# A graph layer's edge loop: six groups a turn with five TensorE lookups instead of eight with six

**Profile.** The page is one execution under the profiler, slowest core; times in us unless marked ns, Lnnn a source line. Parts: engine busy times, 40 slices in busy tenths (PEclk is TensorE's granted clock), DMA queues, the critical chain, the costliest instruction groups (busy, mean ns, idle before and its releaser), DMA issues.

```text
span 1796.0 us, 74403 instructions
## 1 busy us (share of the span) xinstructions
PE 1663.0 (93%) x26166; PEld 1303.4 (73%) x26166; DVE 1426.1 (79%) x3104; ACT 828.1 (46%) x1487; POOL 1329.6 (74%) x1398
## 2 busy tenths in 40 slices
PE   3299999999999999999999999999999999999877
PEld 3277777777777777777777777777777777777666
DVE  7688888888887877777887788788778877878864
ACT  6654445544545444444544444444444444445311
POOL 7677777777777777777777777777777777777762
PEclk9599999999999999999999999999999999999955
DMA  8244444444444444444444444444344344444311
GB/s 203 62 100 99 95 93 95 94 97 93 96 89 87 96 89 87 90 87 90 90 96 88 83 92 89 90 89 92 84 88 97 89 86 90 88 89 90 77 31 37
DMA packets 235015, 161.61 MB, mean 90 GB/s; under 512 B 147253, under 2 KB 210693, under 8 KB 234801
## 3 DMA queue, kind: packets, MB, share of 16 engines
q1 hardware_dynamic: 161940, 76.27, 19.6%
q10 hardware_dynamic: 28970, 62.16, 13.1%
q0 software_dynamic: 44064, 22.65, 10.2%
HBM read 154.05 MB, written 6.77 MB: 90 GB/s over the span
## 4 chain that ended last, share of the span: by engine, by line
POOL 62%; issue 22%; PE 7%; SPq 2%; DVE 2%; DMA 2%; ACT 1%; POOLq 1%; ACTq 0%; DVEq 0%
POOL f_x L566 62%; PE ps L885 2%; PE ps L859 1%; PE ps L940 1%; SPq L496 1%; DMA xr<-in_x 1%; PE ps L866 1%; POOLq L595 1%; DVE q L1125 1%; PE ps L844 1%; ACT q L650 0%; ACT acc L684 0%; ACT f_edge L674 0%; PE ps L867 0%; ACTq L691 0%
## 5 line engine op out<-in xcount | busy, mean ns | idle before, releaser
L566 POOL DMA_INDIRECT f_x<-in_x,f_src x1377 | 1318.3, 957 | 426.9 <-issue 416.4
L885 PE MATMUL ps<-qf,qr 125*128 125x320 bf16 x3720 | 766.0, 299 | 0.0
L1125 DVE TENSOR_TENSOR q<-ps,f_sa 128x1344 f32<-128x1344 f32 (+1 forms) x522 | 605.9, 1202 | 8.2
L885 PE MATMUL ps<-qr 125*128 125x320 bf16 x1860 | 557.5, 300 | 0.0
L885 PEld LDWEIGHTS ps<-qf,qr 125*128 125x128 bf16 x3720 | 353.9, 98 | 132.3
L859 PE MATMUL ps<-q,f_x 128*32 128x84 f32 (+1 forms) x12528 | 356.2, 248 | 66.6 <-DVE q L1125 63.4
L859 PEld LDWEIGHTS ps<-q,f_x 128*32 128x32 f32 x12528 | 275.0, 111 | 156.0 <-DVE q L1125 86.5
L697 ACT ACTIVATE f_th<-f_sc 128x6 f32<-128x6 f32 x261 | 53.4, 204 | 667.7 <-DVE f_sc L1102 667.7
L732 ACT ACTIVATE qr<-q,iota_neg 125x1280 bf16<-125x1280 f16 x186 | 253.5, 1363 | 87.6 <-PE ps L885 50.0
L1098 DVE TENSOR_TENSOR f_prod<-ps,f_x 128x198 f32<-128x198 f32 x261 | 94.5, 362 | 238.1 <-DMA f_x<-in_x,f_src 125.7
L866 PE MATMUL ps<-wz,f_z 128*126 128x32 f32 x2088 | 280.7, 279 | 0.0
(11 more groups left out here) (124 smaller groups left out, 894.6 us busy)
## 6 DMA issues: line engine op xcount, KB each, us to landing
q<-source_places ACTq DMA_DIRECT2D x186, 320.0 KB
f_rows<-edge_relation SPq DMA_DIRECT2D x261, 144.0 KB
f_rhs<-q_table SPq DMA_DIRECT2D x1554, 9.2 KB
f_x<-in_x,f_src POOLq DMA_INDIRECT x1377
f_rows<-edge_window_row SPq DMA_DIRECT2D x261, 48.0 KB
f_src<-in_src_cols SPq DMA_DIRECT2D x254, 3.0 KB, 2.0
q_table<-q SPq DMA_DIRECT2D x5, 643.1 KB
out<-qr SPq DMA_DIRECT2D x5, 280.0 KB
```

Of the source, the lines that this page charges most:

```text
L566: return nc.gpsimd.indirect_dma_start(into, None, table, bass.IndirectOffsetOnAxis(ap=index, axis=0))
L885: last = nc.tensor.matmul(table_ps[o % SUMS], f_hot[:, o % HOTS, t * P:(t + 1) * P], x3[a][:, t * HW:(t + 1) * HW], start=(n == 0), stop=( ...
L1125: nc.vector.tensor_tensor(f_w[:, k % 2, lo:hi, 1:NB + 1, :], vq_ps[k % 2][:, lo:hi, 0:NB].rearrange("p c (b o) -> p c b o", o=1).broadcast ...
```

**Old kernel.**

| | before |
|---|---|
| median of three runs | 1795.27 us |
| the profiled execution | 1797.86 us |
| its span | 1796.0 us |
| TensorE matmul busy | 1663.0 us (93%) |
| VectorE busy | 1426.1 us (79%) |
| GpSimd busy | 1329.6 us (74%) |
| ScalarE busy | 828.1 us (46%) |
| gathers, table matmuls | 1377, 5580 |
| chain that ended last | GpSimd 62%, issue 22%, TensorE 7% |

**Computes.**

```python
x = h[src]; y = h[dst]; c = w_comp[etype]
xb = jnp.einsum('ei,bio->ebo', x, weight)
msg = jnp.einsum('eb,ebo->eo', c, xb)
x_hat = x @ A1_w.T + A1_b
y_hat = y @ A2_w.T + A2_b + rel_emb[etype]
a = jnp.tanh(jax.nn.relu(jnp.sum(x_hat * y_hat, axis=-1) / scale))
nei = jax.ops.segment_sum(a[:, None] * msg, dst, num_segments=N)
last_e = jax.ops.segment_max(jnp.arange(E), dst, num_segments=N)
curr = h[src[last_e]] @ self_loop_weight
h_new = jnp.where((in_deg > 0)[:, None], nei + curr, 0)
out = layernorm(x_in + relu(h_new))
```

**Change tried.** A turn of the loop has six groups instead of eight, and five of them instead of six take their last chunk from TensorE. The 30 matmuls of a table sum are divided anew, 27 in a group and 15 in one; two PSUM banks hold the sums instead of three, and the scattered windows take four banks instead of three, so that a scatter waits for the copy of two groups before. Gathers run six groups ahead, loads of rows three. VectorE picks and reduces at the head of a group instead of around its weights. Ahead of the loop, `f_edge` keeps the turned layout, `accT` is cleared by two DMAs, the first loads are divided otherwise between two queues, and the first subtractions that split the node table are made before the first group.

```diff
-    ZBANK = 4
-    SLOTS = 8
-    RS = 4
+    ZBANK = 3
+    SLOTS = 6
+    RS = 3
...
-    TAKEN = (0, 1, 2, 4, 5, 6)
+    TAKEN = (0, 1, 2, 3, 4)
...
-    CYCLE = 4
+    CYCLE = 6
...
-    SUMS = 3
-    TABLE_PIECES = (((LEAD, 0, 23),), ((LEAD - 1, 23, 30), (LEAD, 0, 15)), ((LEAD - 1, 15, 30), (LEAD, 0, 8)), ((LEAD - 1, 8, 30),))
+    TABLES_EARLY = (((LEAD, 0, 12),), ((LEAD - 1, 15, 30),), ((LEAD - 1, 12, 28),), ((LEAD - 1, 9, 25),), ((LEAD - 1, 6, 22),), ((LEAD - 1, 3, 19),))
+    TABLES_LATE = (((LEAD, 12, 15),), ((LEAD, 0, 12),), ((LEAD - 1, 28, 30), (LEAD, 0, 9)), ((LEAD - 1, 25, 30), (LEAD, 0, 6)),
+                   ((LEAD - 1, 22, 30), (LEAD, 0, 3)), ((LEAD - 1, 19, 30),))
...
-        f_edge = sb("f_edge", [P, 2, NCH], BF16)
-        f_edge_turned = f_edge[:].rearrange("p s (q a) -> p s a q", a=CPP)
+        f_edge = sb("f_edge", [P, 2, CPP, EP], BF16)
...
-        table_ps = [ps[b][:, 0:HW] for b in (3, 6, 7)]
+        table_ps = [ps[6 + k][:, 0:HW] for k in range(HOTS)]
...
-            flat = (k % 2) * FC + c
-            return ps[flat // ZBANK], (flat % ZBANK) * ZC
+            return ps[2 * (k % 2) + c // ZBANK], (c % ZBANK) * ZC
...
-            for k in range(0, RS, 2):
-                load_q(k, k)
+            for k in range(RS):
+                load_q(k, k, HC if k < RS - 1 else FC)
+            sp.wait_ge(last_turned, -(-CPP // LBANK))
+            sp.wait_ge(e_checked, 8)
+            sp.wait_ge(decoded, 13)
+            clear = ROWS // (2 * UW) * (2 * UW)
+            sp.dma_start(accT[:, 0:clear].rearrange("d (r c) -> d r c", c=2 * UW),
+                         zero[HP:HP + D, :].rearrange("d (o c) -> d o c", o=1).broadcast_to([D, clear // (2 * UW), 2 * UW])).then_inc(acc_clear, 16)
+            sp.dma_start(accT[:, clear:ROWS], zero[HP:HP + D, 0:ROWS - clear]).then_inc(acc_clear, 16)
...
-                nc.scalar.copy(f_edge_turned[:, :, n * LBANK:n * LBANK + width, :], turned_ps[n][:, :, 0:width, 0:EP]).then_inc(last_copied, 1)
+                nc.scalar.copy(f_edge[:, :, n * LBANK:n * LBANK + width, :], turned_ps[n][:, :, 0:width, 0:EP]).then_inc(last_copied, 1)
...
-            act.wait_ge(e_stored, 16 * 2 * len(spray(EP)))
-            for lo, hi in ((EW + 1, 3 * EW + 1), (4 * EW + 1, ROWS)):
-                nc.scalar.activation(accT[:, lo:hi], zero[HP:HP + D, 0:1].broadcast_to([D, hi - lo]), ACT.Copy).then_inc(acc_clear, 1)
...
-                if not (peel and k < 1):
-                    pe.wait_ge(z_copied, 2 * g)
                 if not (peel and k < 2):
+                    pe.wait_ge(z_copied, 2 * g - 2)
...
-                    if not (peel and o < SUMS):
-                        pe.wait_ge(picked, m - SUMS + 1)
+                    if not (peel and o < HOTS):
+                        pe.wait_ge(picked, hot_before(m, o) + 1)
...
-                        for ahead, first, stop in TABLE_PIECES[k % CYCLE]:
+                        for ahead, first, stop in TABLES_EARLY[(k + LEAD) % CYCLE]:
+                            if taken(i, k + ahead, peel, end) is not None:
+                                table_sum(i, k + ahead, peel, first, stop)
+                        for ahead, first, stop in TABLES_LATE[(k + LEAD) % CYCLE]:
...
-            for lo, hi in ((0, EW + 1), (3 * EW + 1, 4 * EW + 1)):
-                nc.vector.memset(accT[:, lo:hi], 0.0).then_inc(acc_clear, 1)
-            dve.wait_ge(acc_clear, 4)
...
+            def edge_column(v, i, k):
+
+                first = (k % GPP) * FC
+                return f_edge[:, v, first:first + FC, bass.ds(i * (SLOTS // GPP) + k // GPP, 1)].broadcast_to([P, FC, WIN])
...
-                        chunk_hot(g)
+                        chunk_hot(i, k)
+                        coming = taken(i, k + 1, peel, end) is not None
+                        if coming:
+                            pick(i, k + 1, peel)
+                            choose(i, k + 1, peel)
                         score(g, k, i + k // SLOTS, ahead, LASTC if end and k == groups - 1 else FC - 1 if k in TAKEN and not peel else FC, taken(i, k, peel, end))
-                        coming = taken(i, k + 1, peel, end) is not None
-                        last_weights(g, k, peel and k < 2)
+                        last_weights(i, k, peel and k < 2)
...
-                        if coming:
-                            pick(i, k + 1, peel)
                         weights(g, k)
...
-                        if coming:
-                            choose(i, k + 1, peel)
                         spread(g, k)
-                        if peel and k < 2:
+                        if peel and k == 0:
                             for n in range(SPIECE):
-                                leave_x(n, k)
+                                leave_x(n, 1)
...
+                for n in range(SPIECE):
+                    leave_x(n, 0)
```

More of the change, by code:

```diff
@@ L132, in build @@
     assert SLOTS % RS == 0 and SLOTS % 2 == 0 and 0 < LASTC <= FC and PLACES <= P and KL <= P and R < QP and QW_ROWS >= WIN and N == NPART * NT == GC * NT and E == GC * GN and N % ZB == 0 and NT % QB == 0 and NT % HB == 0
-    assert QROW <= P and SLOTS % 2 == 0 and HSPAN == 2 * NPART * TB and SLOTS <= ENDG <= 2 * SLOTS and NTAKEN % VR == 0 and NTAKEN % HOTS == 0 and NTAKEN % SUMS == 0 and SLOTS % CYCLE == 0 and all(k % CYCLE < 3 for k in TAKEN) and 4 * NTAKEN == 3 * SLOTS and 3 * HT == 30
+    assert QROW <= P and SLOTS % 2 == 0 and HSPAN == 2 * NPART * TB and SLOTS <= ENDG <= 2 * SLOTS and SLOTS == CYCLE and TAKEN == tuple(range(SLOTS - 1)) and 3 * HT == 30
     assert HCOL + GWIN <= 512 and HWCOL + D <= 512 and HW <= 512
-    assert 2 * FC == 3 * ZBANK and 2 * LBANK * EPP <= 1024 and EP <= EPP
+    assert SLOTS % GPP == 0 and FC == 2 * ZBANK and 2 * LBANK * EPP <= 1024 and EP <= EPP
     assert EP <= P and EFULL == EP - 1 and EQ <= EFULL and NT % 2 == 0
@@ L190, in build @@
         f_src = sb("f_src", [P, SLOTS, FC], I32)
-        f_edge = sb("f_edge", [P, 2, NCH], BF16)
-        f_edge_turned = f_edge[:].rearrange("p s (q a) -> p s a q", a=CPP)
-        f_last = f_edge[:, 0, :]
-        f_loc = f_edge[:, 1, :]
+        f_edge = sb("f_edge", [P, 2, CPP, EP], BF16)
         f_s = sb("f_s", [P, FC, WIN], BF16)
@@ L278, in build @@
         ps = [psum(f"ps{i}", [P, 512], F32) for i in range(8)]
-        z_part = [((0, ZBANK), (ZBANK, FC)), ((0, FC - ZBANK), (FC - ZBANK, FC))]
+        z_part = ((0, ZBANK), (ZBANK, FC))
         vq_ps = [ps[4 + k][:, 0:FC * CK].rearrange("p (c k) -> p c k", c=FC) for k in range(2)]
@@ L491, in _, with load_q @@
                                  q3[lo:hi, piece(n)].rearrange("p (b t) a c -> p b (t a c)", t=TB)).then_inc(tables, 16)
-            def load_q(g, k):
-                _, base = nc.values_load_multi_w_load_instructions(bases[0:1, bass.ds(BROW * g, FC)], engines=[mybir.EngineType.SP],
+            def load_q(g, k, chunks):
+                _, base = nc.values_load_multi_w_load_instructions(bases[0:1, bass.ds(BROW * g, chunks)], engines=[mybir.EngineType.SP],
                                                                    skip_runtime_bounds_check_because=IN_RANGE)
-                for c in range(FC):
+                for c in range(chunks):
                     sp.dma_start(f_rhs[QP:KL, k, c].rearrange("n a c -> n (a c)"), q_dram[bass.ds(base[c], QW_ROWS), :]).then_inc(rows_loaded[k], 16)
@@ L534, in turn @@
                         load_rows(g, k % RS)
-                        load_q(g, k % RS)
+                        load_q(g, k % RS, FC)
                         if k < last:
@@ L681, in _ @@
                            rel3[:].rearrange("r (o a) k -> r o (a k)", o=1).broadcast_to([QP, RS * FC, 3 * CK])).then_inc(rel_spread, 1)
-            act.wait_ge(e_stored, 16 * 2 * len(spray(EP)))
-            for lo, hi in ((EW + 1, 3 * EW + 1), (4 * EW + 1, ROWS)):
-                nc.scalar.activation(accT[:, lo:hi], zero[HP:HP + D, 0:1].broadcast_to([D, hi - lo]), ACT.Copy).then_inc(acc_clear, 1)
             act.wait_ge(bases_loaded, 16)
             act.wait_ge(tables, TABLES * 16)
-            for k in range(1, RS, 2):
-                _, base = nc.values_load_multi_w_load_instructions(bases[0:1, bass.ds(BROW * k, FC)], engines=[mybir.EngineType.Activation],
+            for k in range(RS - 1):
+                _, base = nc.values_load_multi_w_load_instructions(bases[0:1, bass.ds(BROW * k + HC, HC)], engines=[mybir.EngineType.Activation],
                                                                    skip_runtime_bounds_check_because=IN_RANGE)
-                for c in range(FC):
-                    act.dma_start(f_rhs[QP:KL, k, c].rearrange("n a c -> n (a c)"), q_dram[bass.ds(base[c], QW_ROWS), :]).then_inc(rows_loaded[k], 16)
+                for c in range(HC):
+                    act.dma_start(f_rhs[QP:KL, k, HC + c].rearrange("n a c -> n (a c)"), q_dram[bass.ds(base[c], QW_ROWS), :]).then_inc(rows_loaded[k], 16)
             act.wait_ge(flag_set, 1)
@@ L702, in copy_z @@
```

(38 more changed lines are left out.)

**Estimate beforehand.** The prediction took TensorE to become the loop's bound at 6.53 us a group, just below GpSimd's old 6.56. Its sum was 1795 - 8 (loop) - 10 (start) + 7 (stalls) = 1784 us; it predicted 1785, between 1765 and 1812.

**After the run.** Change in run time: +1.2%.

The changed kernel takes 1815.71 us, the median of four runs (1813.86 to 1821.72), beside 1795.65 us for the kernel before: a ratio of 1.012, with a 95% interval of 1.0101 to 1.0139. It is 20 us slower. The profiled execution took 1813.86 us, its span is 1811.8 us, so the two profiles differ by 15.8 us.

A forecast was written before the change was run, and what follows sets the result against it.

The forecast's parts named there:

- The bound in the loop: Loop of groups: with 25 table matmuls a group TensorE, at 6.53 us, becomes the bound instead of GpSimd's gathers at 6.46.
- 0.03 below the old pace; over some 250 groups that is 8 us: Whole loop: TensorE's new 6.53 us a group against the gathers' old 6.56 us, a gain of 8 us.
- the 6.18 us that the forecast itself used to price the matmuls: Loop before, where TensorE sets the pace: four groups in 24.73 us; 3.03 us a group is work other than table matmuls.
- The size of the new pace: TensorE's time a group after the change: 3.03 + 25 x 0.140 = 6.53 us.
- VectorE's additional picks do not bind: VectorE in the loop: 5 picks in 6 groups instead of 6 in 8 do not make it the bound.
- The forecast's way to the slower side: Loop: tight handovers among row loads, VectorE and TensorE make a group 6.65 us, 30 us more, about 1814 us; slower 0.21.
- The picks at the head free a table's bank early enough: Head of each group on VectorE: picks there free a table's bank early enough for the split sums; no size given.
- The start: Ahead of the loop: contiguous copy, clearing by DMA and first subtractions moved into VectorE's idleness bring the loop forward about 10 us.
- 7 us for stalls: Three row buffers and six gather slots leave less lead, so stalls once absorbed land on TensorE: 7 us lost.
- The tail: End of the kernel, after the loop's steady pace: nothing counted, 0 us.

**Why the prediction was wrong.**

The forecast was 1785 us (1765 to 1812), faster; measured were 1815.7, slower. The main cause is that TensorE gets 25 table matmuls a group of six chunks instead of 22.5 and becomes the bound of the whole loop, also of its first third, where TensorE had set the pace before too, at fewer matmuls: between groups 6 and 90 a group takes 6.587 us instead of 6.235, which loses 29.6 us. With 3 of the 30 matmuls of each table sum left out and all else kept, the changed kernel took 1777.3 us, 38 less, and was faster than the kernel before. Paces and group times here are read from the starts of VectorE's multiplication of scores, one in each of the 261 groups.

- **The bound in the loop was named rightly.** The forecast said that TensorE would pass GpSimd, and the chain that ended last went from GpSimd with its issue gaps (84% before) to TensorE (82% after).
- **The failed step is "0.03 below the old pace; over some 250 groups that is 8 us".** It held the new pace of TensorE, 6.53 us a group, against 6.56 us, the gathers' pace before, for all groups. But the kernel before ran at that pace only once the gathers' lead was used up. It enters the loop with eight groups gathered, TensorE lags behind them, and until it has caught up it runs at its own speed, the 6.18 us that the forecast itself used to price the matmuls (measured: 6.17 between groups 6 and 60). Between groups 6 and 90 the kernel before took 6.235 us a group and the changed one 6.587, which is 84 x 0.352 = 29.6 us lost; only from group 90 on are they level (6.594 and 6.587). The same by a sum over TensorE's work, as an estimate: in groups 6 to 250 it gets 2.5 x 244 = 610 more table matmuls, 83 us at 0.136, and 16 us of handovers (next point). What the gathers' pace had left it to spare was 160 x (6.594 - 6.18) = 66 us from group 90 on and 30 x (6.349 - 6.18) = 5 us in the 30 groups before. That leaves 28 us, and 29.6 - 1.2 = 28.4 were measured.
- **The size of the new pace was 0.06 us a group too small.** 6.53 was forecast, 6.587 measured. The rest is the handover at the end of a turn. The turn's last table sum releases VectorE's pick, and behind it come the scores and the weights; after the group of only 15 table matmuls TensorE is at the scatter before the weights are, which loses 0.38 us in every turn. With 25 matmuls in every group the pace was 6.523 us and the kernel took 1800.0 us, 16 less. So the estimate from the matmul count was right and the uneven spread was missed; that VectorE's additional picks do not bind held but for this wait. This run also isolates the failed step: with the forecast's own pace met, groups 6 to 250 took 1590.7 us instead of the 1578.8 before, 12 us more where 8 less were forecast, and the whole kernel was still 0.2% slower than before (1.0012 to 1.0032).
- **The forecast's way to the slower side came near the time by another route.** It gave 1814 us for a group of 6.65 us, by tight handovers alone. The time came out at 1815.7, but at 6.587 us a group, of which handovers are 0.064, so 16 us in place of the 30. That it came near is luck.
- **"The picks at the head free a table's bank early enough": right, and worth more than said.** With the picks put back around the weights the kernel was 33 us slower (1848.9 us). By the trace, the tanh of the scores stands behind ScalarE's one-hot at a turn's end, and VectorE's pick and reduction no longer fill that time.
- **The start: 10 us forecast, 14.1 gained and 14.3 lost again by group 6,** where the forecast had 7 us for stalls. The `f_edge` copies fell to 2.94 us, and clearing left ScalarE and VectorE. VectorE then waited for rows of the score table as below. TensorE, besides, begins its table sums at group 2 instead of group 4, since a turn has six groups: by 104 us it has done 69 table matmuls and not 23, an estimated 46 x 0.136 = 6.3 us more. In the kernel after VectorE waits only 1.20 us for them by then, but with six row buffers, where the rows come in time, it waits 2.42 and 1.25 us. The issue of the clearing by another engine (1811 to 1823 us), clearing without a DMA (1819.4) and six row buffers (1814.5) did not bring the lead back; each brought a stall of its own. So the rows' lateness is seen, and what it would be worth to cure it, beside the clearing and the early sums, stays open.
- **The tail was taken as nothing and gives 12.8 us.** Before, the last groups, which have six gathers each, wait for GpSimd: VectorE is idle 3.04 and 3.90 us for gathered rows at groups 256 and 257, whose scores start 7.4 and 8.3 us behind the ones before. After, GpSimd is ahead and they start 4.3 us apart. From group 250 to the last, 260, that makes 8.9 us. The other 3.9 come behind it, and by the trace from TensorE's clock: before, TensorE is busy for 43.18 of the 55 us from 1690 to 1745, at a granted clock of 0.66, and has 0.50, the lower of its two levels (1.2 GHz), until 1780; after, it is busy for 54.89 us at 1.00, and keeps 0.76 and 0.84 in the two halves of 1740 to 1780 us. The eight matmuls of a `weigh` take 1.91 us in the last groups before and 1.06 after.

The waits of VectorE for the rows in the kernel after, groups 0 to 3:

```profile
59.68 0.42 DVE L1080 TENSOR_SCALAR f_oh<-f_rows,iota_p 128x768 bf16<-128x768 bf16 x1 [3.17 <-DMA f_rhs<-q_table]
...
73.44 0.42 DVE L1080 TENSOR_SCALAR f_oh<-f_rows,iota_p 128x768 bf16<-128x768 bf16 x1 [6.21 <-DMA f_rhs<-q_table]
...
79.19 0.43 DVE L1080 TENSOR_SCALAR f_oh<-f_rows,iota_p 128x768 bf16<-128x768 bf16 x1 [1.66 <-DMA f_rhs<-q_table]
...
86.90 0.42 DVE L1080 TENSOR_SCALAR f_oh<-f_rows,iota_p 128x768 bf16<-128x768 bf16 x1 [3.59 <-DMA f_rhs<-q_table]
```

They add up to 14.6 us, and two short ones in groups 4 and 5 to 15.4. In the kernel before VectorE has no wait for these rows between groups 0 and 6, and only one for anything else, 1.24 us for a tanh; the kernel after has 1.20 us for a table sum instead, and 1.1 us less of work for VectorE. So 15.4 + 1.2 - 1.2 - 1.1 = 14.3 us, all of what is lost.

The sum as measured between the two profiles: -14.1 + 14.3 + 29.6 - 1.2 - 12.8 = +15.8 us; the medians differ by 20.

**What to carry to other kernels.**

As this case has it: where two engines run within some per cent of each other and one starts with a lead, the pace read in the middle of the run belongs to the slower one only; the other spends the first part of the run catching up at its own pace. So sum each engine's work from its start to its end, and take the larger, instead of multiplying a difference of paces by the number of groups. When work moves onto an engine that is about to be the bound, spread it evenly: a short group gains nothing if its successor hangs on a chain through the other engines.

**What the runs showed of the hardware.**

A GpSimd memset of 10.61 us over 32 partitions held a VectorE one-hot that began 1.03 us after it until the memset was over (9.80 us instead of 0.42), although they share no data. The Trainium skill, SBUF — State Buffer, section "SBUF: two separate sides", says that VectorE in a two-port mode and GpSimd share a pair of ports which whoever comes first locks for the whole instruction. By that, the trace agrees: the memset began first, and the one-hot ended at 69.49 us, 0.2 us after it. In which mode the one-hot ran, the trace doesn't show.

A table matmul of 320 columns costs 0.136 us in a long stream at the full granted clock of 1.00 ((6.795 - 6.523) / 2: a group takes 6.523 us with 25 of them in each, and 6.795 between two scatters with 27). The Trainium skill, TensorE: Matmul & The Clock Gate, section "Back-to-back issue gap", gives N/2.4 + 2.5 ns for a matmul by itself, 135.8 ns for 320 columns by an estimate from it, and says that at large N this counts too much in a stream of loads and matmuls, with about 131 ns for 512 columns. Here the formula for the single matmul fits the stream, and the stream's figure does not, since 320 columns already take 136 ns; the measurement decides.

Loads that SyncE issues behind or beside a large DMA took longer to issue. Behind the two that clear `accT` (the larger of 1.5 MB, 10.3 us to land) two loads of rows took 2.52 and 2.34 us to issue, 2.15 and 2.39 with six row buffers, and 0.33 and 0.41 with `accT` cleared by GpSimd and no such DMA. With the clearing DMAs issued by ScalarE, SyncE's twelve first loads, under way at the same time, took 15.00 us to issue instead of 8.70.
